# Two groups of each weight block, interleaved by halves of their k tiles

## The chip, the cores and the metric

The kernel runs on one core of one Trainium2 chip. The metric is the device time of one execution, in microseconds (us); a comparison is made on medians of several executions on the same chip.

## The reference

A graph network on 1250 nodes with 1024 features and 20000 edges, four layers in float32. Each layer normalises the rows (`layernorm`, then `relu`) and adds its result to `x`:

```
h = relu(layernorm(x)); x = x + h @ W.T + b0                    # W: 1024 x 1024, scattered from the edges
h = relu(layernorm(x)); h1 = relu(h @ W_self0 + mean(h) @ W_neigh0 + b10)
                        x = x + h1 @ W_self1 + mean(h1) @ W_neigh1 + b11      # mean over in-edges
h = relu(layernorm(x)); x = x + relu(norm_adj @ (h @ W) + b)    # graph convolution with self loops
h = relu(layernorm(x)); u = h @ root + b3 + sum_r mean_r(h) @ weight[r]       # 8 relations
                        z = [u, h] @ w_gate + bg;  x = x + tanh(u) * z + h * (1 - z)
```

## The kernel before

All dense products run on TensorE (PE) as a list of 34 blocks (`BLOCKS`). A block is one 1024 x 512 half of a weight matrix: `edge` (blocks 0 and 1), `self0` (2, 3), `neigh0` (4, 5), `self1` (6, 7), `neigh1` (8, 9), `gcn` (10, 11), 16 halves of the relations (`rel`, 12 to 27), `root` (28, 29), `gate_x` (30, 31), `gate_u` (32, 33). A block has 10 groups, one for each tile of 128 nodes (the last has 98 rows). A group is one PSUM bank, summed over 8 k tiles of 128 features, with three matmuls for each k tile (high and low parts of activations and weights): 24 matmuls of 512 columns. A quarter of a group, two k tiles or 6 matmuls, is a part, and its position in the list a place (`PARTS` = 4, 40 places in a block). `wide_group(group, ks)` issues the matmuls of one place.

The k tiles of the weights lie in a ring of 12 slots (`SLOTS`), so a block's k tiles 4 to 7 take the slots of the block before, k tiles 0 to 3. Those come free one after the other while the last group (n = 9) of that block runs. Then SyncE (SP) issues the load (`load_wide`, 256 KB each), ScalarE (ACT) rounds the tile to its high part (`split_wide_hi`, L901), VectorE (DVE) takes the rest (`split_wide_lo`, L1472), and PE waits for that (`wide_lo`) in group 0 of the new block before it uses the k tile. ACT and DVE do these steps where `weight_prep(place)` puts them in their instruction streams: before the change, k tile 4 at place 0 of the block, 5 and 6 at place 1, 7 at place 2. A block that follows a sum over edges (6, 10, 12) has its k tiles 4 to 7 prepared during that sum.

Every engine runs its own list in order, place after place. At a place ACT and DVE first empty finished banks (`take`, `add_root`), then turn activations and split messages, then prepare weights. Wide groups share three PSUM banks in turn (`BANKS`, `bank_of`). SP stores an emptied relation group (`store_stage`) one group after it.

From block 20 on, sums over the edges of the relations lie between the places: at the places in `EDGE_AT` (on average every 1.75 places in blocks 20 to 27, then every place from group 2 of block 28 on) PE issues two more matmuls (`sum_edges`), for which DVE makes an indicator and the low part of a message (`split_msg_lo`, L1617 and L1619) one place ahead, ACT the high part two places ahead (L957), and DVE adds each pair's bank to the accumulator (`add_edges`, L1603) at the place after. In `root` blocks DVE also adds each finished group (`add_root`, L1611).

The group loop on PE is this:

```
for k in ks:
    ...
    if n == 0:
        pe.wait_ge(wide_lo, split_no(KF * q + k))
    ...
    mm(bank, hi, w_hi_k, k == 0, False)
    mm(bank, hi, w_lo_k, False, False)
    last = mm(bank, lo, w_hi_k, False, k == KF - 1)
```

Of the kernel before, what the change touches and what calls it, by code (L numbers as in the profile page):

```python
# [17 lines left out]
TILES = -(-NODES // P)  # L18
# [5 lines left out]
KF = FEATURES // P  # L24
# [17 lines left out]
BLOCKS = [(name, 0, half) for name in ("edge", "self0", "neigh0", "self1", "neigh1", "gcn") for half in range(2)] + [  # L42
    ("rel", r, half) for half in range(2) for r in range(RELATIONS)] + [
    (name, 0, half) for name in ("root", "gate_x", "gate_u") for half in range(2)]
# [15 lines left out]
EDGE_GROUPS = 2 * TILES  # L60
REL, ROOT, GATE_X, GATE_U = (first_group(name) for name in ("rel", "root", "gate_x", "gate_u"))
# [3 lines left out]
SUMS_AT = {first_group(name) + 2 * TILES: a for name, a in Y_OF.items()}  # L65
# [9 lines left out]
PARTS = 4  # L75
# [24 lines left out]
assert len(EDGE_AT) == 2 * EDGE_TILES and PLACES > PARTS * GATE_U  # L100


ADD_NO = {}
for _p in range(PLACES):
    if EDGE_AT.get(_p - 1, 0) % 2:
        ADD_NO["edge", EDGE_AT[_p - 1] // 2] = len(ADD_NO) + 1
    if _p % PARTS == 0 and ROOT < _p // PARTS <= GATE_X:
        ADD_NO["root", _p // PARTS - 1] = len(ADD_NO) + 1
assert len(ADD_NO) == 2 * PAIRS + GATE_X - ROOT


# [39 lines left out]
def weight_prep(place):  # L151

    group, part = divmod(place, PARTS)
    q, n = divmod(group, TILES)
    if 2 <= n < 6 and part == 2 and q + 1 < len(BLOCKS):
        return [KF * (q + 1) + n - 2]
    if n == 0 and 2 < q < len(BLOCKS) and part < 3 and group not in SUMS_AT:
        return [KF * q + k for k in ([4], [5, 6], [7])[part]]
    return []


# [25 lines left out]
def build(nc, x, src, dst, etype, eweight, b0, self0, neigh0, b10, self1, neigh1, b11, gcn, b2, rel,  # L187
# [23 lines left out]
    with ctx:  # L211
# [51 lines left out]
        at = [0]  # L263
# [267 lines left out]
        def taken(use):  # L531
# [7 lines left out]
            if name == "root":  # L539
                return acc_step, ADD_NO["root", group]  # L540
            if name == "gate_u":
# [298 lines left out]
        def _(act):  # L840
# [62 lines left out]
            def take(group):  # L903
                (name, _, half), n = BLOCKS[group // TILES], group % TILES
                r, bank = ROWS[n], bank_of("group", group)
                if name in ("rel", "gate_x"):
                    i = staged(group)
                    act.wait_ge(group_done, done_no(group))
                    if i >= STAGE_SLOTS:
                        act.wait_ge(stage_stored[i % STAGE_SLOTS], 16 * (i // STAGE_SLOTS))  # L910
                    if i == 0:
                        act.wait_ge(tail_done, TILES)
                    nc.scalar.activation(stage[0:r, i % STAGE_SLOTS, :], bank[0:r, :], ACT.Copy).then_inc(evicted, 1)  # L913
                if name not in Y_OF:
                    return
                a = Y_OF[name]
                act.wait_ge(group_done, done_no(group))
                if half == 0:
                    if a == 0:
                        act.wait_ge(acc_done, ACC_NO["group", first_group("neigh0") - 1])  # L920
                        act.wait_ge(edges_placed, 1)
                    if a == 1:
                        act.wait_ge(acc_done, ACC_NO["group", group - TILES])
                    if a == 2:
                        act.wait_ge(y0_lo, TILES + n + 1)
                    nc.scalar.activation(y_raw[0:r, n, :], bank[0:r, :], ACT.Copy).then_inc(y_copied, 1)
                    return
                nc.scalar.activation(strip(hT_hi, 0, n), as_strip(bank[0:r, :]), ACT.Copy).then_inc(y1_hi, 1)
                act.wait_ge(y_copied, TILES * a + n + 1)
                nc.scalar.activation(strip(hT_lo, 0, n), as_strip(y_raw[0:r, n, :]), ACT.Copy).then_inc(y0_hi, 1)  # L930
# [75 lines left out]

            for p in range(PARTS * EDGE_GROUPS, PLACES):
                group, part = divmod(p, PARTS)
                if part == 0 and EDGE_GROUPS < group <= GATE_U:
                    take(group - 1)  # L1010
                if part == 0 and group in SUMS_AT:
                    sums(SUMS_AT[group], group // TILES)
                if group < GATE_U:
                    for t, c, f in TURN_AT.get(p, ()):
                        turn_hi(t, c, f)
                    if part == PARTS - 1 and group in SUMS_AT:
                        sums_rest(SUMS_AT[group])
                if p in NORM_AT:
                    root_of_variance(1, NORM_AT[p])
                if p - 1 in NORM_AT:  # L1020
                    h_tile(1, NORM_AT[p - 1])
                if p == DEGREES_AT:
                    act.wait_ge(degrees_ready, 1)
                    nc.scalar.activation(deg_std[:, :], deg_std[:, :], ACT.Sqrt).then_inc(deg_root, 1)
                if p + 2 in EDGE_AT:
                    split_msg_hi(EDGE_AT[p + 2])
                for j in (weight_prep(p) if group <= GATE_U else ()):
                    split_wide_hi(j)
# [11 lines left out]
        def _(pe):  # L1040
# [183 lines left out]
            for p in range(PARTS * EDGE_GROUPS, PLACES):  # L1224
                group, part = divmod(p, PARTS)
                if group < GATE_U:
                    if part == 0 and group in SUMS_AT:
                        for i in range(SUM_GROUPS):
                            sum_counts(SUMS_AT[group], i)
                    for t, c, f in TURN_AT.get(p, ()):  # L1230
                        turn(t, c, f)
                    if p == PLACES_SUMMED:
                        sum_places()
                    if p - 1 in HOT_AT:
                        count_batch(HOT_AT[p - 1])
                    wide_group(group, [2 * part, 2 * part + 1])
                if p in EDGE_AT:
                    sum_edges(EDGE_AT[p])
            for p in range(PARTS * GATE_U, PARTS * GROUPS):
                group, part = divmod(p, PARTS)  # L1240
# [6 lines left out]
        def _(dve):  # L1247
# [357 lines left out]
            def add_root(group):  # L1605
                half, n = divmod(group - ROOT, TILES)
                r, no = ROWS[n], ADD_NO["root", group]
                dve.wait_ge(group_done, done_no(group))
                dve.wait_ge(acc_step, no - 1)
                into = acc[0:r, n, HALF * half:HALF * half + HALF]  # L1610
                V.tensor_tensor(into, bank_of("group", group)[0:r, :], into, ALU.add).then_inc(acc_step, 1)  # L1611
# [84 lines left out]
            for p in range(PARTS * EDGE_GROUPS, PLACES):  # L1696
                group, part = divmod(p, PARTS)
                if EDGE_AT.get(p - 1, 0) % 2:
                    add_edges(EDGE_AT[p - 1] // 2)
                if part == 0 and ROOT < group <= GATE_X:  # L1700
                    add_root(group - 1)
                if part == 0 and EDGE_GROUPS < group <= REL:
                    take(group - 1)
                if part == 0 and group < GATE_U:
                    (name, _, half), n = BLOCKS[group // TILES], group % TILES
                    if group in SUMS_AT:
                        sums(SUMS_AT[group], group // TILES)
                    if name in Y_OF and half and n in ADD_COUNTS_AT[Y_OF[name]]:
                        add_counts(Y_OF[name], ADD_COUNTS_AT[Y_OF[name]].index(n))
                if group < GATE_U:  # L1710
                    for t, c, f in TURN_AT.get(p, ()):
                        turn_lo(t, c, f)
                    if part == PARTS - 1 and group in SUMS_AT:
                        after_sums(SUMS_AT[group], TILES - 1)
                if p in NORM_AT:
                    take_moments(1, NORM_AT[p])
                if p - 1 in NORM_AT:
                    take_norm(1, NORM_AT[p - 1])
                if p in PLACE_AT:
                    place_edges(PLACE_AT[p])  # L1720
                if p in HOT_AT:
                    make_hot(HOT_AT[p])
                if p == DEGREES_AT:
                    take_degrees()
                if p == PARTS * (REL + TILES):
                    decode()
                if p + 1 in EDGE_AT:
                    split_msg_lo(EDGE_AT[p + 1])
                for j in (weight_prep(p) if group <= GATE_U else ()):
                    if j < EDGE_TABLE_TILES:  # L1730
                        sum_raw(j)
                    split_wide_lo(j)
# [33 lines left out]
```

## Time and profile before

| | us |
|---|---|
| median of three runs | 2701.66 (2697.03 to 2708.05) |
| the profiled execution, own time | 2702.76 |
| its span in the trace | 2701.0 |
| mean granted clock of TensorE | 0.946 of full speed |

The profiled execution is 1.76 us longer than its span (what lies around the first and last instruction), and 1.1 us longer than the median. Busy times in the profile are sums over one engine; a "wait" is idle time of an engine, put down to the instruction that ended it. A matmul of 512 columns is listed with some 0.39 us, but the next one starts 0.227 us after it, so a gap on PE has to be read from start to start.

### The profile page before, as it was taken

The page shows a single profiled execution, that of the slowest core. Times are in us where ns is not written, and L with a number is a line of the kernel's source. Part 1 is how long each engine was busy: PE and PEld are TensorE (multiplying, and loading weights), DVE is VectorE, ACT ScalarE, POOL GpSimd, SP SyncE. Part 2 cuts the span into 40 slices and gives each one's busy share as a digit, 9 for nine tenths or more (in the row PEclk, how much of TensorE's full clock was granted, in tenths as well). Part 3 has the DMA queues.
Part 4 walks back from the last instruction along what each step waited for, and adds up shares of the span by engine and source line. Part 5 has one row for each costly group of instructions (what it writes and reads, how often), then busy time and mean ns, then how long its engine had stood idle before and what let it go on. Part 6 is the DMA issues. An engine that isn't in the chain of part 4 may idle for free.

```text
span 2701.0 us, 32317 instructions
## 1 busy us (share of the span) xinstructions
PE 2541.9 (94%) x11598; PEld 1996.9 (74%) x11598; DVE 1265.8 (47%) x2433; ACT 782.4 (29%) x1372; POOL 1360.8 (50%) x1078
## 2 busy tenths in 40 slices
PE   6859799996999999999999999999999999999798
PEld 3337587784788787887788888877878788777586
DVE  6776767331331254255100110245444456777775
ACT  4542131120211213212211211333333334445442
POOL 5888788886777000000577500243444425666576
PEclk6559899998999999999999999999999999999799
DMA  6663533348421252263422322455555545566743
GB/s 199 165 123 35 97 52 58 62 82 101 74 57 32 79 172 83 78 222 131 152 79 85 103 81 77 143 158 164 160 158 163 160 147 165 171 195 207 185 131 121
DMA packets 186516, 331.52 MB, mean 123 GB/s; under 512 B 73144, under 2 KB 74024, under 8 KB 186374
## 3 DMA queue, kind: packets, MB, share of 16 engines
q1 hardware_dynamic: 102038, 236.92, 27.9%
q0 software_dynamic: 84160, 92.68, 17.9%
q8 instruction: 86, 1.41, 0.2%
q14 instruction: 56, 0.46, 0.1%
q10 hardware_dynamic: 176, 0.06, 0.0%
HBM read 241.10 MB, written 88.44 MB: 122 GB/s over the span
## 4 chain that ended last, share of the span: by engine, by line
PE 85%; DVE 7%; DMA 5%; issue 1%; ACT 1%; POOL 0%; DVEq 0%; ACTq 0%; SPq 0%; POOLq 0%
PE bank L1042 85%; DMA land<-atab 3%; DVE wide L1472 1%; DVE same L1345 1%; DVE partial L1446 1%; DVE split L1619 1%; DMA raw<-in_L_gnn_weight 1%; DVE acc L1603 1%; DMA raw<-in_L_gnn_W_neigh 0%; DVE acc L1516 0%; DVE counts L1528 0%; ACT key_row L861 0%; ACT wide L901 0%; DVE hT_lo L1463 0%; DVE before L1349 0%
## 5 line engine op out<-in xcount | busy, mean ns | idle before, releaser
L1042 PE MATMUL bank<-wide,hT_hi 128*128 128x512 f32 (+1 forms) x5440 | 1712.4, 396 | 44.1 <-DVE wide L1472 37.8
L1042 PEld LDWEIGHTS bank<-wide,hT_hi 128*128 128x128 f32 (+1 forms) x5440 | 1006.9, 187 | 284.8 <-DVE wide L1472 28.9
L1042 PE MATMUL bank<-wide,hT_lo 128*128 128x512 f32 (+1 forms) x2720 | 1069.3, 393 | 0.0
L823 POOL DMA_INDIRECT msg<-ytab,row_r x352 | 404.4, 1149 | 619.7 <-DVE split L1619 374.0
L1042 PEld LDWEIGHTS bank<-wide,hT_lo 128*128 128x128 f32 (+1 forms) x2720 | 508.8, 187 | 119.9
L1472 DVE TENSOR_TENSOR wide<-raw,wide 128x512 fp32r<-128x512 f32 x272 | 186.5, 703 | 517.8 <-ACT wide L901 517.7
L913 ACT ACTIVATE stage<-bank 128x512 f32<-128x512 f32 (+1 forms) x180 | 107.7, 598 | 676.6 <-PE bank L1042 669.0
L957 ACT ACTIVATE split<-msg,inv_r 128x512 fp32r<-128x512 f32 x352 | 247.5, 719 | 167.3 <-PE bank L1042 143.2
L788 POOL DMA_INDIRECT atab<-cnt_a,idx x157 | 265.1, 1689 | 55.2 <-issue 55.2
L1603 DVE TENSOR_TENSOR acc<-bank,acc 128x512 f32 x176 | 121.7, 691 | 321.0 <-PE bank L1042 320.1
L1619 DVE SCALAR_TENSOR_TENSOR split<-msg,inv_r,split 128x512 fp32r<-128x512 f32 x352 | 262.2, 745 | 12.0 <-ACT split L957 12.0
L788 POOL DMA_INDIRECT wtab<-wsum,idx x132 | 218.2, 1653 | 61.7 <-issue 38.4
L1042 PE MATMUL bank<-split,one_hot 128*128 128x512 f32 x704 | 231.7, 414 | 13.0 <-DVE split L1619 13.0
L901 ACT ACTIVATE wide<-raw 128x512 fp32r<-128x512 f32 x272 | 164.0, 622 | 250.0 <-DMA raw<-in_L_gnn_W_neigh 109.9
L812 POOL DMA_INDIRECT inv_r<-inv_tab,inv_at x176 | 174.0, 988 | 95.6 <-issue 56.1
L807 POOL IOTA iota_ri<- 128x128 int32 x1 | 0.2, 233 | 381.5 <-DVE acc L1550 381.5
L802 POOL DMA_INDIRECT edge_tab<-edge_code,edge_pos x157 | 161.2, 1027 | 50.6 <-issue 50.6
L1042 PE MATMUL bank<-hT_lo,counts 128*128 128x512 f32 (+1 forms) x600 | 148.6, 403 | 33.0 <-DVE counts L1528 31.7
L1042 PEld LDWEIGHTS bank<-split,one_hot 128*128 128x128 f32 x704 | 134.6, 195 | 53.2 <-DVE split L1619 19.9
L1042 PEld LDWEIGHTS bank<-hT_lo,counts 128*128 128x128 f32 (+1 forms) x600 | 114.5, 192 | 63.7 <-issue 36.6
L1042 PE MATMUL bank<-hT_hi,counts 128*128 128x512 f32 (+1 forms) x600 | 142.8, 392 | 0.0
L1463 DVE TENSOR_TENSOR hT_lo<-bank,hT_hi 128x512 fp32r<-128x512 f32 (+2 forms) x144 | 81.6, 589 | 119.5 <-ACT hT_hi L893 119.5
(192 smaller groups left out, 1642.6 us busy)
## 6 DMA issues: line engine op xcount, KB each, us to landing
ytab<-stage SPq DMA_DIRECT2D x144, 256.0 KB, 2.8
raw<-in_L_gnn_weight SPq DMA_DIRECT2D x128, 256.0 KB, 5.2
counts_raw<-atab SPq DMA_DIRECT2D x30, 640.0 KB, 4.7
land<-atab SPq DMA_DIRECT2D x30, 640.0 KB, 6.3
x<-acc SPq DMA_DIRECT2D x27, 512.0 KB, 5.0
atab<-zeros SPq DMA_DIRECT2D x20, 640.0 KB, 4.4
wtab<-zeros SPq DMA_DIRECT2D x2, 4096.0 KB, 17.7
raw<-wtab SPq DMA_DIRECT2D x32, 256.0 KB, 4.6
```

The lines of the kernel that those rows point to most:

```text
L788: pool.indirect_dma_start(out=tabs[j], out_offset=bass.IndirectOffsetOnAxis(ap=idx[:, m, t:t + 1], axis=0), in_=val[:, t - first_col:t - f ...
L802: pool.indirect_dma_start(out=edge_tab, out_offset=bass.IndirectOffsetOnAxis(ap=edge_pos[:, t:t + 1], axis=0), in_=edge_code[:, t:t + 1], ...
L812: pool.indirect_dma_start(out=inv_r[:, t:t + 1], out_offset=None, in_=inv_tab, in_offset=bass.IndirectOffsetOnAxis(ap=inv_at[:, t:t + 1], ...
L823: pool.indirect_dma_start(out=msg[:, i % MSG_SLOTS, :], out_offset=None, in_=ytab[half], in_offset=bass.IndirectOffsetOnAxis(ap=row_r[:, t ...
L901: nc.scalar.activation(wide_of(j, 0), raw_of(j), ACT.Copy).then_inc(wide_hi, 1)
L913: nc.scalar.activation(stage[0:r, i % STAGE_SLOTS, :], bank[0:r, :], ACT.Copy).then_inc(evicted, 1)
L957: nc.scalar.activation(split[:, i % SPLIT_SLOTS, 0, :], msg[:, i % MSG_SLOTS, :], ACT.Copy, scale=inv_r[:, t:t + 1]).then_inc(split_hi, 1)
L1042: return nc.tensor.matmul(o, l, r, start=start, stop=stop, **kw)
L1463: V.tensor_tensor(hT_lo[:, f, cols], turn_bank[unit % 3][:, 0:WIDTH[c]], hT_hi[:, f, cols].bitcast(FP32), ALU.subtract).then_inc(turned_lo, 1)
L1472: V.tensor_tensor(wide_of(j, 1), raw_of(j), wide_of(j, 0).bitcast(FP32), ALU.subtract).then_inc(wide_lo, 1)
L1603: V.tensor_tensor(into, banks[6 + pair % 2][:, :], into, ALU.add).then_inc(acc_step, 1)
L1619: V.scalar_tensor_tensor(out=split[:, at_slot, 1, :], in0=msg[:, i % MSG_SLOTS, :], scalar=inv_r[:, t:t + 1], in1=split[:, at_slot, 0, :]. ...
```

## The change

Blocks 3 to 31 (`PAIRED`) issue their first two groups in another order. With (group, part): before, (0,0) (0,1) (0,2) (0,3) (1,0) (1,1) (1,2) (1,3); after, (0,0) (0,1) (1,0) (1,1) (0,2) (0,3) (1,2) (1,3). So PE goes through k tiles 0 to 3 for both groups, each in its own bank, and then through k tiles 4 to 7 for both. Group 0 ends at place 5 instead of 3 and is emptied at place 6 instead of 4; group 1 ends and is emptied where it was. In these blocks the preparation of k tiles 4, 5 and 6, and 7 moves from places 0, 1, 2 to places 1, 2, 3.

```
+PAIRED = range(EDGE_GROUPS // TILES + 1, GATE_U // TILES)
+PAIR_ORDER = [(0, 0), (0, 1), (1, 0), (1, 1), (0, 2), (0, 3), (1, 2), (1, 3)]
+
+
+def part_at(place):
+
+    q, at = divmod(place, PARTS * TILES)
+    if q in PAIRED and at < len(PAIR_ORDER):
+        return TILES * q + PAIR_ORDER[at][0], PAIR_ORDER[at][1]
+    return divmod(place, PARTS)
+
+
+
+TAKE_AT = {_p + 1: part_at(_p)[0] for _p in range(PARTS * EDGE_GROUPS, PARTS * GATE_U) if part_at(_p)[1] == PARTS - 1}
...
-    if _p % PARTS == 0 and ROOT < _p // PARTS <= GATE_X:
-        ADD_NO["root", _p // PARTS - 1] = len(ADD_NO) + 1
+    if ROOT <= TAKE_AT.get(_p, 0) < GATE_X:
+        ADD_NO["root", TAKE_AT[_p]] = len(ADD_NO) + 1
...
-    if n == 0 and 2 < q < len(BLOCKS) and part < 3 and group not in SUMS_AT:
-        return [KF * q + k for k in ([4], [5, 6], [7])[part]]
+    if n == 0 and 2 < q < len(BLOCKS) and group not in SUMS_AT:
+        return [KF * q + k for k in (([], [4], [5, 6], [7]) if q in PAIRED else ([4], [5, 6], [7], []))[part]]
...
-                if part == 0 and EDGE_GROUPS < group <= GATE_U:
-                    take(group - 1)
+                if p in TAKE_AT:
+                    take(TAKE_AT[p])
...
-                    wide_group(group, [2 * part, 2 * part + 1])
+                    now, its_part = part_at(p)
+                    wide_group(now, [2 * its_part, 2 * its_part + 1])
...
-                if part == 0 and ROOT < group <= GATE_X:
-                    add_root(group - 1)
-                if part == 0 and EDGE_GROUPS < group <= REL:
-                    take(group - 1)
+                if ROOT <= TAKE_AT.get(p, 0) < GATE_X:
+                    add_root(TAKE_AT[p])
+                if EDGE_GROUPS <= TAKE_AT.get(p, 0) < REL:
+                    take(TAKE_AT[p])
```

## Rows read from the trace of the kernel before

**Rows 1.** The page: busy time by engine, and the chain by engine.
```profile
PE 2541.9 (94%) x11598; PEld 1996.9 (74%) x11598; DVE 1265.8 (47%) x2433; ACT 782.4 (29%) x1372; POOL 1360.8 (50%) x1078
...
PE 85%; DVE 7%; DMA 5%; issue 1%; ACT 1%; POOL 0%; DVEq 0%; ACTq 0%; SPq 0%; POOLq 0%
```

**Rows 2.** Waits of PE from 371 to 1760 us: total, times, longest.
```profile
PE bank L1042 <- DVE wide L1472: 8.9, 3, 3.3
...
PE bank L1042 <- DVE hot_tile L1418: 0.6, 2, 0.4
```

**Rows 3.** Waits of PE from 1760 to 2528 us.
```profile
PE bank L1042 <- DVE wide L1472: 5.3, 9, 1.5
```

**Rows 4.** Timeline of PE, start of block 9: start, duration, instruction, [idle before].
```profile
883.84 0.63 PE L1042 MATMUL bank<-wide,hT_hi 128*128 128x512 f32 x2
...
887.73 0.39 PE L1042 MATMUL bank<-wide,hT_lo 128*128 128x512 f32 x1
890.46 0.73 PE L1042 MATMUL bank<-wide,hT_hi 128*128 128x512 f32 x2 [2.35 <-DVE wide L1472]
...
894.68 1.22 PE L1042 MATMUL bank<-wide,hT_hi 128*128 128x512 f32 x2 [3.25 <-DVE wide L1472]
```

**Rows 5.** The chain through block 9's start: start, duration, what.
```profile
881.28 11.97 DMA raw<-in_L_gnn_W_neigh
```

**Rows 6.** Timeline of PE, start of block 13.
```profile
1317.12 0.63 PE L1042 MATMUL bank<-wide,hT_hi 128*128 128x512 f32 x2
...
1319.65 0.39 PE L1042 MATMUL bank<-wide,hT_lo 128*128 128x512 f32 x1
1323.33 1.22 PE L1042 MATMUL bank<-wide,hT_hi 128*128 128x512 f32 x2 [3.29 <-DVE wide L1472]
```

**Rows 7.** Timeline of ACT, start of block 13.
```profile
1320.03 0.60 ACT L913 ACTIVATE stage<-bank 98x512 f32<-98x512 f32 x1 [7.61 <-DMA ytab<-stage]
1321.92 0.63 ACT L901 ACTIVATE wide<-raw 128x512 fp32r<-128x512 f32 x1 [1.30 <-DMA raw<-in_L_gnn_weight]
```

**Rows 8.** Timeline of DVE, start of block 13.
```profile
1322.58 0.69 DVE L1472 TENSOR_TENSOR wide<-raw,wide 128x512 fp32r<-128x512 f32 x1 [20.78 <-ACT wide L901]
1323.61 2.03 DVE L1472 TENSOR_TENSOR wide<-raw,wide 128x512 fp32r<-128x512 f32 x3 [0.33 <-ACT wide L901]
```

**Rows 9.** Three stretches: busy by engine, then granted clock, DMA share, GB/s.
```profile
894.70:899.40 4.70, 4.70 (x11) 3.73 (x12) 1.29 (x2) 1.12 (x2) 0.00 (x0) 0.50 0.80 330
...
1323.40:1329.60 6.20, 6.20 (x15) 4.85 (x16) 2.02 (x3) 2.03 (x4) 4.94 (x5) 0.50 0.50 180
...
1430.00:1700.00 270.00, 270.00 (x1191) 220.42 (x1190) 26.41 (x40) 50.39 (x90) 76.19 (x77) 1.00 0.26 86
```

**Rows 10.** Timeline of PE, start of block 29.
```profile
2306.59 0.74 PE L1042 MATMUL bank<-wide,hT_hi 128*128 128x512 f32 x2 [0.27 <-DVE wide L1472]
...
2309.25 0.74 PE L1042 MATMUL bank<-wide,hT_hi 128*128 128x512 f32 x2 [0.53 <-DVE wide L1472]
...
2311.92 0.62 PE L1042 MATMUL bank<-split,one_hot 128*128 128x512 f32 x2
...
2313.77 0.63 PE L1042 MATMUL bank<-split,one_hot 128*128 128x512 f32 x2
```

**Rows 11.** Timeline of DVE, start of block 29.
```profile
2305.86 1.28 DVE L1472 TENSOR_TENSOR wide<-raw,wide 128x512 fp32r<-128x512 f32 x2
2307.06 0.68 DVE L1603 TENSOR_TENSOR acc<-bank,acc 128x512 f32 x1
...
2307.86 0.74 DVE L1619 SCALAR_TENSOR_TENSOR split<-msg,inv_r,split 128x512 fp32r<-128x512 f32 x1
2308.52 0.68 DVE L1472 TENSOR_TENSOR wide<-raw,wide 128x512 fp32r<-128x512 f32 x1
```

**Rows 12.** Timeline of PE in block 0, whose four open banks change after every three matmuls.
```profile
217.22 0.62 PE L1042 MATMUL bank<-wide,hT_hi 128*128 128x512 f32 x2
...
220.62 0.62 PE L1042 MATMUL bank<-wide,hT_hi 128*128 128x512 f32 x2
```

## The prediction

> **What bounds the kernel now.** I read the page first: PE is busy 94% of the span and makes 85% of the chain that ended last [rows 1]. So the kernel is a stream of matmuls, and an edit that leaves the number of matmuls alone can only win or lose pauses between them. The next view is PE's waits. The change touches blocks 3 to 31. I took the waits from inside block 2 to the end of block 31 and cut them at 1760 us, before the first block that begins among sums over edges. Before that PE waited three times for a prepared weight tile, 8.9 us in all, and twice for a table of the degree count (0.6 us); after it nine times, 5.3 us in all, the longest 1.5 [rows 2, 3]. Twelve waits in 29 blocks: most blocks begin without one. Third, the timeline of PE at these places shows which k tile was late, and how long the pause really is. A matmul is listed with 0.39 us but the next starts 0.227 us later (five k tiles, 15 matmuls, from 217.22 to 220.62 [rows 12]), so each listed wait hides another 0.16. Block 13: last start 1319.65, next due 1319.88, next start 1323.33, 3.45 us lost where the view lists 3.29 [rows 6]. Last, the granted clock: 0.50 for 4.7 us after the pause in block 9 and for 6.2 us after that in block 13, where PE had waited over 3 us, and 1.00 over 270 us without a pause [rows 9]. These two stretches at half speed (1.2 in place of 2.4 GHz) cost another 2.35 and 3.1 us, which no list of waits shows.
>
> **The change, part by part.** *The order on PE.* k tiles 4 to 7 are wanted 12 matmuls later, 12 x 0.227 = 2.72 us, or more where sums over edges lie between. A wait shorter than that goes, a longer one loses 2.72. The waits are costed one kind at a time.
>
> *Block 9* (k tiles 6 and 7 late). It starts at 883.84 [rows 4]. k tile 6 would be wanted after 30 matmuls, at 890.65, and was ready at 890.46: no wait. k tile 7 would be wanted at 891.33 and was ready at 894.68: its transfer took 11.97 us [rows 5], and nothing in the change shortens it. Before: 2.50 + 3.41 + 2.35 of slow clock = 8.26. After: 3.35 + 2.35, since the pause is as long as the last one before the slow stretch. I take 2.6 us won; if the clock stays up 4.9.
>
> *Block 13* (k tile 4). It starts at 1317.12 [rows 6], so k tile 4 would be wanted after 24 matmuls, at 1322.56. ACT was held until 1320.03 by a store that had to leave its staging slot, then until 1321.92 by the transfer [rows 7], and DVE finished at 1323.27 [rows 8]: PE starts at 1323.33 as before, 0.77 late. k tile 5 ends on DVE at about 1323.61 + 2.03/3 = 1324.29 and is wanted at 1324.01, which is another 0.33 with PE's start; 6 and 7 come at the rate at which PE uses them. After: 1.1. Before: 3.45 + 3.1 of slow clock = 6.55. I take 5.45 won, with the clock staying up, as it did through the pause of 2.35 listed in block 9, after which one k tile ran without doubling its time [rows 4]. If it falls all the same, 2.35.
>
> *The edge blocks, 21 to 31.* Here DVE is late, not a transfer: the preparation stands in its list behind the adds and splits. The loss is 5.3 + 9 x 0.16 = 6.7 us [rows 3]. In block 29 PE waits for k tiles 5 and 7 [rows 10]; DVE did 5 and 6 from 2305.86, then the add, the indicator and the split, then 7 from 2308.52 [rows 11]. In the new list each preparation stands one place later and is wanted two places later, so DVE has one more place. That is 1.85 us where every place has an edge (2311.92 to 2313.77 [rows 10]) and 1.36 (6 x 0.227) where one has none. Against it stand losses of at most 1.5 + 0.16. Eight go, and of the longest up to 0.3 stays: 6.4 won. If DVE is the limit and only the name of the wait changes, 0.
>
> *Block 4* (0.6 listed for two waits, 0.9 lost [rows 2]). PE waits for DVE's degree tables at places 2 and 4, and k tile 4 stands before the first of them in DVE's list; it now comes behind. Half of it, 0.5; bounds 0 and 0.9.
>
> *The moved emptying of group 0.* ACT's copy (0.60 [rows 7]) or DVE's add comes two places later, between two others that stay. Who waits for it: group 3, which takes the same bank at place 12, now six places or 8.2 us after group 0 ends instead of eight or 10.9; and SP, whose store of group 0 (in blocks 6 and 7 its load of the residual rows) goes out 2.7 us later. The loads of k tiles 0 to 3 of the next block stand ahead of that store in SP's list, those of 4 to 7 are seven groups away, and POOL's list is not passed at all. Nothing on PE shows a wait for a bank of these blocks, so 0. If a copy were held as at the start of block 13 (to 1320.03, 2.9 us after its group's end at 1317.12 [rows 6, 7]) there would still be 8.2 - 2.9 - 0.6 = 4.7 us of cover.
>
> *Two banks open at once.* Block 0 does this with four banks, changing after every three matmuls, at 0.227 us a matmul [rows 12]. So a change of bank costs nothing; 0.
>
> **The sum.** 2.6 + 5.45 + 6.4 + 0.5 = 14.95 us off the profiled execution's own 2702.76: **2687.8**, rounded 2688. That execution lies 1.1 above the median of 2701.66, so against the median it is 13.7 us or 0.51%. About 0.5% is what a measurement of this kernel can tell from no change, so the forecast sits at the edge of what shows.
>
> **The rivals.** *The clock falls anyway in block 13 (or block 9's pause is not shortened).* For it: the trace has a slow stretch behind both long pauses, and only one row that shows what a shorter one does. Against it is that row: after 2.35 listed the k tile ran with 0.73 for its first two matmuls, after 3.29 with 1.22 [rows 4, 6]. It takes 3.1 off the sum: 2690.9, 0.40% faster than the median.
>
> *DVE is the real limit in the edge blocks.* Its steps there are 0.60 a weight tile, 0.80 for an add with the indicator, 0.66 for a split [rows 11]. With the first moved to later places, the adds and splits of the next edges could come late, and PE would wait at its edge matmuls instead. Against it: a pair of edges costs DVE 0.8 + 2 x 0.66 + 0.2 = 2.3 us in two places of 3.7, and PE has no wait for a split before 2528 us among the views of [rows 3]. It would give 2687.8 + 6.4 = 2694.2, 0.28% faster.
>
> *Breaking up the k loop itself is dear, and the kernel gets slower.* If each half group begun in another bank let the clock fall as after the pause in block 13, a block would lose 3.1 us and 29 blocks 90: 2687.8 + 90 = 2778. It decides from 1 us a block on (14.95 + 13.5 over 29). Against it: the open banks of block 0 run at full rate [rows 12], and the granted clock is 1.00 where PE does not pause [rows 9]. The Trainium skill gives, in "TensorE: Matmul & The Clock Gate", section "Loop structure matters more than you think", as the good loop the one that issues all k tiles of an output tile before the next tile's, and as the bad one a loop with a wait for a transfer between its matmuls. By the first half of that rule the change is a step back, by the second a step forward; this trace agrees with the second half (both slow stretches follow such a wait) and shows nothing for the first.
>
> **How the numbers follow.** Chances: forecast (with its own bounds) 0.55, clock falls anyway 0.18, DVE the limit 0.21, the k loop dear or any other loss 0.06. The forecast's own range goes from all bounds taken well, 4.9 + 6.55 + 6.7 + 0.9 = 19.05 or 2683.7, to 2690, where about half of the edge blocks' or of block 9's share is missing. The range goes down to 2681, with some of the scatter of the runs before (2697.03 to 2708.05), and up to 2696, past the second rival. Faster by over 0.5% is most of the forecast's share and little of the others': 0.52. Within 0.5%: 0.42. Slower: 0.06.
>
> **What would show it.** Right: PE's waits for prepared weights after 1760 us are gone or under 0.5 us in all; block 13 begins with a pause near 1 us and no slow stretch; block 9 keeps one pause of about 3.4 us, on k tile 7 alone; mean clock just under 0.95. Wrong: waits for the split (L1619) before the tail, waits for a bank's copy at place 12 of a block, a clock under 1.00 inside blocks that do not pause, or transfers at blocks 9 and 13 that take another time than in this trace, since 8 of the 15 us hang on these two.

## The result, and the profile after

| | before | after |
|---|---|---|
| median, same chip (8 runs each) | 2697.98 us (2687.95 to 2708.05) | 2679.51 us (2676.5 to 2684.1) |
| the profiled execution, own time | 2702.76 us | 2678.24 us |
| its span | 2701.0 us | 2676.5 us |
| mean granted clock | 0.946 | 0.950 |

The ratio is 0.9936 [0.9917, 0.9955], 0.64% faster; the medians are 18.5 us apart. The forecast was 2688, which is 13.7 us below the median of three runs shown beforehand; the measured time lies 8.5 us below the forecast, and 1.5 below the low end of its range, 2681.

PE was the bound and still is. This is the page of after, busy time and chain by engine; in the chain DVE has 4% where it had 7 [rows 1]:

```profile
PE 2534.4 (95%) x11598; PEld 1997.4 (75%) x11598; DVE 1265.9 (47%) x2433; ACT 782.7 (29%) x1372; POOL 1364.6 (51%) x1078
...
PE 85%; DMA 5%; DVE 4%; POOL 3%; issue 2%; ACT 1%; DVEq 0%; ACTq 0%; SPq 0%; POOLq 0%
```

The waits of PE in after, first from 371 to 1760 us, then from 2500 us on (line waited for: total, times, longest). Block 21 starts at 1753.63 here, so its first places fall into the first view. From 1760 to 2500 us the view is empty:

```profile
PE bank L1058 <- DVE counts L1545: 28.7, 7, 9.2
PE bank L1058 <- DVE hT_lo L1480: 1.6, 3, 0.5
PE bank L1058 <- DVE counts L1549: 1.6, 2, 1.2
PE bank L1058 <- DVE wide L1489: 0.5, 1, 0.5
```
```profile
PE bank L1058 <- DVE split L1636: 13.0, 14, 1.9
PE bank L1058 <- DVE wide L1489: 5.3, 1, 5.3
PE bank L1058 <- DVE acc L1620: 1.0, 1, 1.0
```

Of 8.9 us of waits for prepared weights before 1760 us one of 0.5 is left [rows 2], of nine after it none [rows 3], and the degree tables are no longer waited for. The 5.3 us belong to block 33, which the change leaves in the old order.

PE at block 13 in after, start, duration, [idle before]. There are two short pauses, 0.67 and 0.30 us from start to start beyond the 0.227 of a matmul, in place of 3.45, and the clock stays up behind them: 0.74 for two matmuls, not 1.22 [rows 6]. The windows view under it (busy by engine, then granted clock, DMA share, GB/s) shows 1.00 right behind these pauses, and over the 270 us without any [rows 9]:

```profile
1308.57 0.63 PE L1058 MATMUL bank<-wide,hT_hi 128*128 128x512 f32 x2
...
1313.82 0.39 PE L1058 MATMUL bank<-wide,hT_lo 128*128 128x512 f32 x1
1314.72 0.74 PE L1058 MATMUL bank<-wide,hT_hi 128*128 128x512 f32 x2 [0.51 <-DVE wide L1489]
1315.30 0.40 PE L1058 MATMUL bank<-wide,hT_lo 128*128 128x512 f32 x1
1315.83 0.73 PE L1058 MATMUL bank<-wide,hT_hi 128*128 128x512 f32 x2
```
```profile
1316.00:1322.00 6.00, 6.00 (x27) 4.88 (x28) 1.09 (x2) 2.02 (x4) 4.72 (x5) 1.00 0.44 155
1430.00:1700.00 270.00, 270.00 (x1190) 220.18 (x1189) 26.42 (x40) 50.60 (x90) 70.62 (x73) 1.00 0.25 86
```

Why k tile 4 is still late there is in ACT's timeline: as in [rows 7] a copy is held by a store, then the rounding by the load.

```profile
1311.41 0.60 ACT L929 ACTIVATE stage<-bank 98x512 f32<-98x512 f32 x1 [7.55 <-DMA ytab<-stage]
1313.31 0.63 ACT L917 ACTIVATE wide<-raw 128x512 fp32r<-128x512 f32 x1 [1.30 <-DMA raw<-in_L_gnn_weight]
1314.42 1.95 ACT L917 ACTIVATE wide<-raw 128x512 fp32r<-128x512 f32 x3 [0.48 <-DMA raw<-in_L_gnn_weight]
```

Block 29, PE and then DVE, in after: edge matmuls every 1.84 us with no pause [rows 10], and the preparation in three steps, each a place later than in [rows 11]:

```profile
2287.76 0.63 PE L1058 MATMUL bank<-split,one_hot 128*128 128x512 f32 x2
...
2289.60 0.63 PE L1058 MATMUL bank<-split,one_hot 128*128 128x512 f32 x2
```
```profile
2286.17 0.68 DVE L1489 TENSOR_TENSOR wide<-raw,wide 128x512 fp32r<-128x512 f32 x1
...
2288.36 1.29 DVE L1489 TENSOR_TENSOR wide<-raw,wide 128x512 fp32r<-128x512 f32 x2
...
2290.43 0.68 DVE L1489 TENSOR_TENSOR wide<-raw,wide 128x512 fp32r<-128x512 f32 x1
```

Block 9 is where after differs most from the forecast. There is no pause at all, because no transfer is late: ACT waited 0.16 us for the last k tile, where the one of before landed 11.97 us after its start [rows 5].

```profile
883.91 1.66 ACT L917 ACTIVATE wide<-raw 128x512 fp32r<-128x512 f32 x3
885.73 0.63 ACT L917 ACTIVATE wide<-raw 128x512 fp32r<-128x512 f32 x1 [0.16 <-DMA raw<-in_L_gnn_W_neigh]
```

Where the difference of the two traces arises, from the start of a block's first matmul on PE (us):

```
start of block    before      after     before - after
 9                883.84     883.22      0.62
10               1042.38    1033.34      9.04
13               1317.12    1308.57      8.55
14               1378.09    1364.33     13.76
21               1767.40    1753.63     13.77
32               2569.30    2546.75     22.55
33               2632.75    2609.01     23.74
end of span      2701.0     2676.5      24.5
```

So block 9 gave 8.4 us, block 13 5.2, the edge blocks 8.8; blocks 14 to 20, which never waited, nothing. The last 2 us lie in block 32 and the tail, which the change doesn't touch. Over the fourteen traces of this study block 32 takes 62.2 to 63.5 us, and from block 33's start to the end it takes 67.3 to 68.3 where block 33 is as before, so a difference of this size needs no cause in the change.

### The profile page after: what moved, and what is told of

Its sections match the earlier page's. It is cut to its first block, busy times and chain, and to the rows that moved or that the text cites. A ratio compares the mean times of both kernels' runs of the same rounds, so it can differ in the third digit from the quotient of the medians.

```text
span 2676.5 us, 32317 instructions
## 1 busy us (share of the span) xinstructions
PE 2534.4 (95%) x11598; PEld 1997.4 (75%) x11598; DVE 1265.9 (47%) x2433; ACT 782.7 (29%) x1372; POOL 1364.6 (51%) x1078
## 4 chain that ended last, share of the span: by engine, by line
PE 85%; DMA 5%; DVE 4%; POOL 3%; issue 2%; ACT 1%; DVEq 0%; ACTq 0%; SPq 0%; POOLq 0%
PE bank L1058 85%; DMA land<-atab 4%; POOL wtab L804 2%; DVE same L1362 1%; DVE counts L1545 1%; DVE wide L1489 0%; DMA raw<-in_L_gnn_weight 0%; DVE acc L1533 0%; DVE partial L1463 0%; DVE acc L1620 0%; DVE split L1636 0%; DVE hT_lo L1480 0%; ACT key_row L877 0%; ACT hT_hi L909 0%; DMA rows_f<-in_edge_weight 0%
## 6 DMA issues: line engine op xcount, KB each, us to landing
wtab<-zeros SPq DMA_DIRECT2D x2, 4096.0 KB, 17.6
```

## The experiments

Two theories went in. Mine: the change gives PE's waits for k tiles 4 to 7 up to 2.7 us more cover, and the order on PE does it, place by place. The rivals: one of the two pauses (blocks 9, 13) was not there in most executions anyway, so that the profiled one flattered the change; DVE's moved list does it, not PE's order; breaking the k loop costs something that the gain hides. Intervals from block start to block start are the measure (a quiet block is one of blocks 14 to 19, which never wait), since they leave out what happens elsewhere. They are collected behind the runs.

**Before, once more** (no edit), to see which pauses come again.

> The kernel before, unchanged, for a second trace. Theory A (block 9's late transfer is a chance event of one execution, so the changed kernel's trace won 8.3 us there without the change having done it): block 9 begins without a wait over 1 us, while block 13 (3.3 us listed) and the nine waits of the edge blocks (5 us in all) come again. Theory B (the late transfer belongs to the old order, and the change removed it): block 9 again has waits over 5 us in all. Span 2701 less about 8 by A (2693), 2701 by B.

2688.28 us, one execution, beside a median of 2691.95 for before (27 runs, 2679.33 to 2703.74). The edge blocks repeat to 0.1 us, and both long pauses came again, but not what followed them. PE's two pauses, and the windows behind them:

```profile
884.91 1.22 PE L1042 MATMUL bank<-wide,hT_hi 128*128 128x512 f32 x2 [3.05 <-DVE wide L1472]
...
1313.22 0.74 PE L1042 MATMUL bank<-wide,hT_hi 128*128 128x512 f32 x2 [2.94 <-DVE wide L1472]
```
```profile
885.00:888.00 3.00, 3.00 (x7) 2.40 (x8) 0.77 (x2) 1.11 (x2) 0.00 (x0) 0.50 0.79 295
1313.20:1317.20 4.00, 3.98 (x17) 3.21 (x18) 1.97 (x3) 1.81 (x3) 3.09 (x4) 1.00 0.76 276
```

Block 9 has one pause of 3.05 where the trace of before had two, 2.35 and 3.25 [rows 4], and block 13 lost no clock after 2.94. So neither theory came out: block 9 was late again, but by less. And the 3.1 us of slow clock in the forecast's block 13 are no fixed cost.

**Only the edge blocks, and only the others.**

```diff
-PAIRED = range(EDGE_GROUPS // TILES + 1, GATE_U // TILES)
+PAIRED = range(21, GATE_U // TILES)                      # edge blocks
+PAIRED = range(EDGE_GROUPS // TILES + 1, 21)             # the others
```

> Only blocks 21 to 31 are paired. The prediction's term for them was 6.4 us, DVE late and each wait shorter than a place; the changed kernel's trace shows 8.8 from the start of block 21 to that of block 32. If this share stands by itself: 6.5 to 9 us faster than before, no wait for prepared weights after 1760 us, block 13's wait of 3.3 us as before. Rival (the edge blocks won only because PE reached them earlier, against POOL's and the transfers' own pace): under 3 us won there, waits for the split instead.

> Only blocks 3 to 20 are paired. Blocks 13 and 4 give 5.5 to 6 us, block 9 between 0 and 8.3 depending on its transfer: 6 to 14 us faster. The nine waits after 1760 us stay, 5 us in all. With the run on the edge blocks the two gains should add to the whole change's (18.5 us by the medians). Rival: the waits after 1760 us change too, and the sum is not additive by more than 4 us.

Edge blocks: 2683.42 (12 runs), 0.9958 [0.9934, 0.9981]. The others: 2682.83 (12 runs), 0.9971 [0.9955, 0.9987]. Below the median of before that is 8.5 and 9.1 us, together 17.6 where the whole has 18.5. By the ratios it is 11.3 and 7.8 us, 19.1 for 17.3. So the parts add up, as far as intervals of 4 to 6 us either way can tell. PE's waits say the same, here from 1745 to 2500 us with the edge blocks changed, and then with them left:

```profile
PE bank L1058 <- DVE split L1636: 0.4, 1, 0.4
```
```profile
PE bank L1058 <- DVE wide L1489: 5.1, 9, 1.3
```

**Only the order on PE, and only the moved preparation.**

```diff
# order alone
-        return [KF * q + k for k in (([], [4], [5, 6], [7]) if q in PAIRED else ([4], [5, 6], [7], []))[part]]
+        return [KF * q + k for k in ([4], [5, 6], [7], [])[part]]
# preparation alone
-    if q in PAIRED and at < len(PAIR_ORDER):
-        return TILES * q + PAIR_ORDER[at][0], PAIR_ORDER[at][1]
     return divmod(place, PARTS)
```

> The paired order on PE, but k tiles 4 to 7 prepared at places 0, 1, 2 as before. If the order gives the slack and the moved preparation only block 4's half microsecond: within 2 us of the changed kernel, 16 to 19 us faster than before, no waits for weights after 1760 us. Rival (the preparation had to move, since it holds up the splits of the edges and the degree tables): waits for the split or the tables appear, and 5 us or more of the gain is lost.

> The old order on PE, but k tiles 4 to 7 prepared at places 1, 2, 3 in blocks 3 to 31. If in the edge blocks the preparation is held by DVE's list, which follows PE place by place, each of the 11 blocks loses a place more, 1.36 to 1.85 us: the nine waits of 5 us grow to some 11 waits of 20 us, 10 to 20 us slower than before; blocks 14 to 20 stay at 54.5 us, since there nothing in the lists follows PE between places 0 and 3. Rival (the transfers hold the preparation, so a place more or less in the lists changes nothing): within 3 us of before, nine waits, 5 us.

The order alone: 2676.47 (10 runs), 0.9942 [0.9924, 0.996], all of the gain but 0.6 us in block 4. The preparation alone: 2708.03 (10 runs), 1.0066 [1.0043, 1.0088], 21 us slower than before on its chip (2686.74), and the edge blocks take 822.8 us for 801.9, while blocks 14 to 19 stay at 54.5. PE's waits from 1745 to 2528 us with the preparation alone (block 21 starts at 1752.41 there), against nine and 5.3 us in [rows 3]:

```profile
PE bank L1056 <- DVE wide L1487: 17.0, 16, 2.1
```

In the new order the moved preparation has one effect of its own: block 4 takes 58.23 us with it, 58.83 without it in the new order. That is the 0.6 listed for the degree tables.

**All five pairs of groups in the new order**, four more breaks of the k loop in each block, with nothing else to win.

```diff
-    if q in PAIRED and at < len(PAIR_ORDER):
-        return TILES * q + PAIR_ORDER[at][0], PAIR_ORDER[at][1]
+    if q in PAIRED:
+        pair, at = divmod(at, len(PAIR_ORDER))
+        return TILES * q + 2 * pair + PAIR_ORDER[at][0], PAIR_ORDER[at][1]
```

> All five pairs of groups in blocks 3 to 31 are interleaved by halves of their k tiles, five times as many breaks in the k loop as in the changed kernel. If an open bank costs nothing: blocks 14 to 20 stay at 54.50 us each, granted clock 1.00 there. Rival (a break in the k loop is dear): blocks 14 to 20 grow by four times what the changed kernel lost there; 1 us a break would make 58.5 us.

2670.84, one execution. Quiet blocks take 54.56 us for 54.50, at full clock over 210 us (the windows view):

```profile
1430.00:1640.00 210.00, 210.00 (x925) 170.99 (x924) 20.40 (x31) 39.35 (x71) 60.62 (x63) 1.00 0.26 88
```

In the edge blocks PE waited twice for a split, 2.2 us in all: with every group turned over DVE's list does come into it.

**The causes of the two late transfers, in the old order.** In the kernel before, SP issues ten loads of the last layer's bias rows (512 KB each) ahead of block 13's weights, and POOL ends a long list of indirect scatters (`edge_tab`, L802) shortly before block 9. One run moves the first to six groups later, the other holds POOL's last 30 scatters until group 5 of block 8 is done, so that they end inside block 9.

```diff
-                if group == REL + 6:
+                if group == REL + 12:
# the other run
             for t in range(USED_COLS):
+                if t == USED_COLS - 30:
+                    pool.wait_ge(group_done, done_no(first_group("neigh1") + 5))
```

> The kernel before with the ten loads of the output bias into the accumulator (512 KB each) issued at block 13's third group instead of block 12's seventh. If they are what makes block 13's weights late: no wait there, the interval from block 13's start to block 14's falls from 57.8 to 61.0 us (before, two traces) to 54.5. Rival (the store that holds ACT's copy, or the gathers by POOL, make them late): the wait stays over 2 us.

> The kernel before, with POOL's last 30 scatters of edge codes held until block 8's sixth group is done, so that they end some 15 us after block 9's start, not around it. Six traces so far show some 5 us of slow transfers (under 100 GB/s while loads are waiting) that begin 2 to 6 us after the last scatter. If the end of the scatter brings them: block 9 begins without a wait for weights, interval from block 9's start to block 10's 150.3 us, and transfers near 900 us are slow, if any wait there. Rival (a chance event near block 9, or the scatter's traffic itself): a wait of over 2 us in block 9 as in two of three traces of the old order.

With the bias rows later (2686.93, one execution) block 13 takes 54.50 us, a quiet block's time; ACT finds all four k tiles there (its timeline, no idle time before the second row; before, [rows 7]):

```profile
1309.35 0.60 ACT L913 ACTIVATE stage<-bank 98x512 f32<-98x512 f32 x1 [4.90 <-PE bank L1042]
1309.84 2.18 ACT L901 ACTIVATE wide<-raw 128x512 fp32r<-128x512 f32 x4
```

With the scatters later (2687.82, one execution) block 9 has no pause. This is POOL's last scatter and the DMA throughput around the same loads (last column GB/s), first in before, then with the scatters held:

```profile
879.95 0.96 POOL L802 DMA_INDIRECT edge_tab<-edge_code,edge_pos  x1 [0.30 <-issue]
```
```profile
879.00:882.00 3.00, 3.00 (x14) 2.11 (x13) 0.00 (x0) 0.14 (x1) 1.60 (x2) 1.00 0.51 166
882.00:885.00 3.00, 3.00 (x15) 2.26 (x13) 0.00 (x0) 0.96 (x2) 0.00 (x0) 1.00 1.55 88
885.00:888.00 3.00, 3.00 (x14) 2.25 (x12) 1.30 (x2) 0.68 (x2) 0.00 (x0) 1.00 0.24 38
888.00:891.00 3.00, 0.65 (x3) 0.48 (x3) 0.69 (x1) 0.63 (x1) 0.00 (x0) 1.00 0.55 86
891.00:894.00 3.00, 0.43 (x2) 0.00 (x0) 0.07 (x1) 0.63 (x1) 0.00 (x0) 0.77 1.01 353
```
```profile
895.09 0.96 POOL L804 DMA_INDIRECT edge_tab<-edge_code,edge_pos  x1 [0.30 <-issue]
```
```profile
882.00:885.00 3.00, 3.00 (x15) 2.42 (x14) 1.70 (x3) 0.75 (x2) 2.16 (x3) 1.00 1.00 372
885.00:888.00 3.00, 3.00 (x15) 2.46 (x14) 1.29 (x2) 1.12 (x2) 2.39 (x3) 1.00 1.01 380
```

In before, loads that a little later ran at 353 GB/s ran at 38 to 88 from 882 to 891, beginning 2 us behind the start of the last scatter. With the scatters held the loads ran at 372 and 380 between them, so running scatters did not slow them. Whether transfers behind the held scatters' end are slow could not be seen, since no load was waiting there. And this execution alone proves little: three of the five other traces of the old order (edge blocks only, preparation only, bias later) have no pause over 0.4 us in block 9 either.

The fourteen traces together say more. Take the eight loads around block 9's start, its own k tiles 4 to 7 and block 10's 0 to 3. In seven traces the last scatter starts 1.3 to 3.9 us before block 9 does, and the slowest of the eight loads takes 8.2 to 12.0 us from issue to landing; in the other seven it starts between 0.1 us before and 15.5 after block 9, and no load takes over 6.7. So the slow transfers go with the end of the scatters. All five traces of the old order with POOL's list as it was are among the first seven, and two of the eight of the new order (the order alone, and the fourth version below). In after the last scatter stands at 884.37, and ACT had block 9's k tile 7 at 885.73 already. So the change did not cover a late transfer there: in that execution none was late for block 9. Whether the new order shifts POOL's list against PE's, and so makes the collision rarer, or whether that is chance, is not shown.

**After, once more, and what could still be had.** The first has no edit. The second puts block 33 in the new order too; the third adds the later bias loads, and the loads of the last k tiles 4 to 7 one group earlier in SP's list; the fourth adds all five pairs to that.

```diff
-PAIRED = range(EDGE_GROUPS // TILES + 1, GATE_U // TILES)
+PAIRED = [*range(EDGE_GROUPS // TILES + 1, GATE_U // TILES), GATE_U // TILES + 1]
...
-                wide_group(group, [2 * part, 2 * part + 1])
+                now, its_part = part_at(p)
+                wide_group(now, [2 * its_part, 2 * its_part + 1])
# added in the third
-                if group == REL + 6:
+                if group == REL + 12:
...
-                if j == TILES + 2:
+                if j == TILES + 1:
# added in the fourth
-    if q in PAIRED and at < len(PAIR_ORDER):
-        return TILES * q + PAIR_ORDER[at][0], PAIR_ORDER[at][1]
+    if q in PAIRED and (q < GATE_U // TILES or at < len(PAIR_ORDER)):
+        pair, at = divmod(at, len(PAIR_ORDER))
+        return TILES * q + 2 * pair + PAIR_ORDER[at][0], PAIR_ORDER[at][1]
```

> The changed kernel, unchanged, beside the next three on one chip, for a second trace and a second ratio. By the blocks' intervals in the traces so far (edge blocks 8.6, block 13 3.6, block 9 3.4 in the mean, block 4 0.6, block 8 0.3): 16 us faster than before, ratio 0.994. Rival (the gain in block 9 was chance): 13 us, ratio 0.995. Blocks 21 to 31: 793 us from the start of block 21 to that of block 32.

> The first two groups of the last block (33) are paired too. There PE waits 5.4 us and then runs 2.4 us' worth slow, because the loads of k tiles 4 to 7 are issued late. If pairing takes 2.7 us off a wait and no more: 2.7 us faster than the changed kernel. Rival (the last stretch is paced by POOL's and DVE's work on the output, not by PE): no gain.

> The last block paired, its loads of k tiles 4 to 7 issued one group earlier in SP's list, and the ten loads of the output bias after block 13's start. If the waits named are the transfers': block 13 begins without a wait (1.1 us won), block 33 too (5.4 + 2.4 won): 8 to 9 us faster than the changed kernel. Rival (the last stretch is paced by POOL): 1 to 3 us.

> As the run before, with all five pairs of groups of blocks 3 to 31 interleaved. Pairing the last two groups frees the slots of k tiles 0 to 3 2.7 us earlier, but there are hardly waits left for it to remove (0.5 us after block 3 in the changed kernel). Expected the same as the run before within 2 us, less 0.06 us a block for the breaks (2 us). Rival (the earlier loads also meet fewer slow transfers): 3 us or more faster than the run before.

| | median, us | ratio to before (2694.47, 11 runs) |
|---|---|---|
| after | 2677.55 (6 runs) | 0.9933 [0.9912, 0.9954] |
| and block 33 | 2668.97 (6) | 0.991 [0.989, 0.9929] |
| and the loads moved | 2665.98 (5) | 0.9894 [0.9874, 0.9914] |
| and all five pairs | 2672.35 (6) | 0.9918 [0.9899, 0.9937] |

After repeats: 16.9 us here, 18.5 there. From the start of block 33 to the end of the span after takes 67.5 us, with block 33 paired 64.2, with the loads moved too 59.7, and the wait of 5.3 us becomes 2.7, then none. The first step is 3.2 us in the trace and 8.6 in the medians; the intervals overlap and more than the 3.2 is not shown. With the loads moved the median is the lowest, 28.5 us below before's, though its interval overlaps with that of block 33 alone. All five pairs on top of it add nothing: their median is 6.4 us higher, again with overlapping intervals.

The intervals, us, one trace each. Values in parentheses are from runs whose own edit changes that stage otherwise, and stay out of the means, as do the two runs with all five pairs. A dash means not taken; of the traces with a dash under 21 to 32, the two of the old order have 801.2 and 801.7, the two that are wholly in the new one 793.2 and 793.4.

```
                                    9 to 10                                  13 to 14                          21 to 32
old order   before                  158.54                                   60.97                             801.90
            before again            155.31                                   57.82                             801.81
            edge blocks only        150.27                                   58.96                             -
            preparation only        149.76                                   59.56                             (822.8)
            bias later              150.90                                   (54.50)                           -
            scatters later          (149.73)                                 59.31                             -
            others only             -                                        -                                 802.15
            mean without ( )        152.96                                   59.32                             801.95
new order   after                   150.12                                   55.76                             793.12
            others only             150.48                                   55.98                             -
            order only              150.42                                   55.25                             793.30
            after again             149.78                                   55.87                             793.09
            and block 33            149.51                                   55.65                             -
            and the loads moved     150.31                                   (54.51)                           -
            edge blocks only        -                                        -                                 793.47
            mean without ( )        150.10                                   55.70                             793.25
gain                                  2.9                                      3.6                               8.7
```

With 0.6 in block 4 and 0.3 in block 8 (54.82 to 54.51) this makes 16.1 us, and 13.2 without block 9, where it is not shown that the gain is the change's.

## Why the prediction was right, and where it was wrong

*The mechanism held where it was put to the test.* PE's order gives the cover in the edge blocks and block 13: the order alone has their gain, the preparation alone loses time, and blocks that never waited didn't move. In block 9 it was not tested (below). The sum on record was 14.95 us; the stages give 16.1 in the mean of their traces, 13.2 without block 9, and the medians 16.9 and 18.5, each with some 5 us either way.

*What failed first is the base of the sum.* The gains were taken off one time as if it were fixed. It was made against one profiled execution (2702.76) and a median of three runs (2701.66), and the range's low end got only "some of the scatter". On the four occasions the unchanged kernel had medians of 2697.98, 2691.95, 2686.74 and 2694.47, single runs from 2679.33 to 2708.05. The execution of the forecast was near the top, and much of that is one stage: from the start of block 5 to that of block 6, where the counts are made, the fourteen traces need 177.4 to 187.7 us, in the mean 182.5 in the old order and 182.9 in the new, and before's 186.5. The view of [rows 2] has this as PE's longest wait, in a line that the prediction passed over; here it is in before, then in before again:

```profile
PE bank L1042 <- DVE counts L1528: 31.7, 5, 12.7
```
```profile
PE bank L1042 <- DVE counts L1528: 23.8, 7, 7.2
```

Of the 8.5 us by which the time lies below 2688, 3.7 are the base (2701.66 to 2697.98) and 4.8 the effect (18.5 for 13.7). Either alone would have stayed within the range (2684.3 and 2683.2); together they pass its low end. Of the 4.8, 1.2 is what the stages gave beyond the sum, 1.3 is the step from the profiled execution to the median, and 2.4 is what the medians show beyond the stages, which is less than their interval.

*The term of the sum that was mis-sized is the edge blocks: 6.4 for 8.7 us, and the upper bound of 6.7 was too small as well.* "5.3 + 9 x 0.16" counts only what the list shows. Each listed wait also spreads the next matmuls: behind the one in block 29 the first two take 0.74 where they otherwise take 0.63 [rows 10], 0.11 more; that is 1 us over nine. Read from start to start over blocks 21 to 31, before has nine listed gaps more than after, 6.9 us in all, and fifteen more that are too short for the list, 1.6 us in all: these spreads, and a few short waits. Nothing remained of the longest wait. The places named were right, and no wait for a split took over: the rival that DVE is the limit falls, at 793.25 us for 801.95.

*Block 9: 2.6 forecast and 2.9 in the mean, from traces that spread over 9 us; that they agree is luck.* "Its transfer took 11.97 us, and nothing in the change shortens it" is true of that execution, but no property of the block: in the traces of the old order the block took 149.8 to 158.5 us. The prediction's own sign of being wrong, a transfer that takes another time, came true. Whether the slow stretch hits its loads goes with the time at which POOL's scatters end. In none of the eight traces of the new order was one of block 9's own four loads late (5.1 us at most), so the cover of 2.72 us was never used there. In the pair of traces that was profiled, before had the collision and after had not: 8.4 of 24.5 us, of which nothing is shown to be the change's.

*Block 13: 5.45 forecast, 5.2 in that pair, 3.6 in the mean.* The pause of about 1 us and the clock staying up came as forecast (0.67 and 0.30, clock 1.00). But the slow stretch that was to be saved was not the same in every execution: over the first 6 us behind the pause the granted clock was 0.50 in before, 0.71 or 0.72 in three other traces of the old order, and 1.00 in before again. Nor is a pause of 2.35 safe, as the forecast took it to be. With only the edge blocks changed, block 13 (still in the old order) has this pause, and the clock behind it is 0.58 over 3 us:

```profile
1307.95 0.80 PE L1058 MATMUL bank<-wide,hT_hi 128*128 128x512 f32 x2 [2.40 <-DVE wide L1489]
```
```profile
1308.00:1311.00 3.00, 3.00 (x7) 1.92 (x8) 1.96 (x3) 1.52 (x3) 2.39 (x3) 0.58 1.03 380
```

The rival, that the clock falls anyway, falls all the same: the pauses left in the new order are 1.0 us at most, and two matmuls behind them take 0.74 or less.

*Block 4: 0.5 forecast, 0.6 measured.* It is the one thing that the moved preparation brings.

*Breaking the k loop costs nothing that shows*: 54.50 us for a quiet block in both orders, 0.06 for four breaks more. The Trainium skill prints, in "TensorE: Matmul & The Clock Gate", section "Loop structure matters more than you think", the loop with all k tiles of an output tile in a row as the good one. Beyond these 0.06 us no run here shows a price for another order. The loop that it prints as the bad one waits for a transfer between the matmuls; the trace of before agrees that this costs, 3.45 us in block 13 and 6.2 us at 0.50 behind it [rows 6, 9].

*The moved emptying of group 0 at 0* stands: no bank is waited for in the new blocks.

*Open.* Why transfers are slow behind the scatters, what shifts the scatters' end against block 9 and whether the new order does, and what makes the stage of the counts vary. They were seen and not explained.

## What to carry to other kernels

Where a new block of weights arrives late, give PE something that needs only the first half of it: two half groups in two banks cost nothing here and cover 2.7 us, while moving only the preparation back cost 21. Before costing such a change, take the profile of before more than once: a late transfer that stands in one trace may be a collision that the next one misses, and the base of this sum, a median of three runs, was off by more than some of its terms. Where the cause of a late load can be moved out of its way (ten bias loads six groups later), that is worth more than cover for it, 4.8 us for 3.6 in block 13.

## What the runs showed of the hardware

- In before, transfers fell to 38 to 88 GB/s for 9 us behind POOL's last indirect scatter, where they otherwise ran at 350 to 380. Ten traces had loads waiting in the 10 us behind the last scatter. In nine of them the throughput fell under 100 GB/s for 1 us or more while at least two loads were waiting, beginning 2 to 9 us after that scatter's start; in the tenth (block 33 paired too) 107 was the least. With the scatters held it did not fall at the old place.
- A pause of PE of some 3 us did not always cost clock: 3.29 us listed in block 13 was followed by 6.2 us at 0.50, 3.05 in block 9 by 0.50 too, 2.94 in block 13 by 1.00. And 2.40 in block 13, with only the edge blocks changed, was followed by 0.58 over 3 us.
- The first two matmuls after a pause took 0.73 or 0.74 us where they otherwise take 0.63, with the clock up: behind 0.30 and 0.67 us in block 13 of after, and behind 2.94 listed in before again.
